# Fetching the experts' token rows by number instead of multiplying by one-hot tables

### What is the reference?

```python
eid = sel.reshape(-1)                      # top 8 of 64 experts per token
tok = jnp.repeat(jnp.arange(T), K)
oh = jax.nn.one_hot(eid, E, dtype=jnp.int32)
pos = jnp.sum(jnp.cumsum(oh, axis=0) * oh, axis=-1) - 1
valid = pos < CAP                          # CAP = 64
slot = jnp.where(valid, pos, CAP)
xin = jnp.zeros((E, CAP + 1, Hd), x.dtype).at[eid, slot].set(x[tok])
inp = xin[:, :CAP]
h = silu(einsum('ech,ehi->eci', inp, wg)) * einsum('ech,ehi->eci', inp, wu)
out = einsum('eci,eih->ech', h, wd)        # H = 256, I = 96
...
vals = NVFP4_LUT[idx]                      # codes of the second layer's MLP
vals = vals.reshape(N, K // block, block) * scales[:, :, None]
```

### What was edited?

The normed rows of each tile are stored as they are to a table in memory (`token_rows`). The one-hot tables are written in fp16 and multiplied by one column that holds each token's number, so that TensorE yields the number of the token in each slot; VectorE turns these into indices, and GpSimd's queue gathers the rows from the table, two transfers of 128 rows for each group, into one of three buffers. TensorE transposes the gathered rows. Tables and numbers run up to four groups ahead, gathers three. The split into halves is gone. Apart from that, the scales of each load of codes come in one transfer (two for the down matrix) instead of eight.

```diff
+    hrows = nc.dram_tensor("token_rows", (T * P, DM), f32, kind="Internal").ap()
...
+        idx = [at(small + 984 + 2 * i, 2).bitcast(u32) for i in range(4)]
+        token_id, row_id = at(small + 992, T // 2).bitcast(f16), at(small + 996, 1)
...
-        h_hi = [at((A1 + 360, XB + 5120)[t // 4] + DM * (t % 4), DM) for t in range(T)]
-        spot = [at(A0 + 7168 + 2048 * i, T, 2 * P) for i in range(2)]
-        negpos = at(XB, T, E)
+        spot = [at(A0 + 7168 + 1024 * i, T * P).bitcast(f16).rearrange("p (q t c e) -> p q t c e", q=2, c=CAP, e=2) for i in range(2)]
+        places_c = at(XB + 6656, CAP).bitcast(f16).rearrange("p (c e) -> p c e", e=2)
+        negpos = at(XB, T * E // 2).bitcast(f16).rearrange("p (t e) -> p t e", e=E)
+        xg = [at((A1 + 360, A1 + 872, XB + 5120)[i], 2, DM) for i in range(3)]
...
+        IDS_BANK = [(5, 4, 7)[g] if g < 3 else 4 + (g + 1) % 2 for g in range(NG)]
         EARLY = T - 2
...
                 if which < 2:
                     src, scales = ((gpk, gsc), (upk, usc))[which]
                     sp.dma_start(pk[i].bitcast(i32), src[:, c * QC:(c + 1) * QC]).then_inc(pk_loaded[i], 16)
-                    for r in range(8):
-                        sp.dma_start(sc[i][16 * r:16 * r + 16, :], scales[r:r + 1, c * QC:(c + 1) * QC].to_broadcast([16, QC])).then_inc(pk_loaded[i], 16)
+                    sp.dma_start(sc[i], scales[:, c * QC:(c + 1) * QC].unsqueeze(1).to_broadcast([8, 16, QC])).then_inc(pk_loaded[i], 16)
                 else:
                     sp.dma_start(pk[i].bitcast(i32).rearrange("p (a b) -> p a b", b=DM), dpk[:, 2 * c:2 * c + 2, :]).then_inc(pk_loaded[i], 16)
                     blocks = dsc.rearrange("(a r) b -> r a b", r=8)
-                    for r in range(8):
-                        sp.dma_start(sc[i][16 * r:16 * r + 16, :].rearrange("p (a b) -> p a b", b=DM),
-                                     blocks[r:r + 1, 2 * c:2 * c + 2, :].to_broadcast([16, 2, DM])).then_inc(pk_loaded[i], 16)
-
-            for q, tile, early in ((0, 1, True), (1, 2, True), (2, 2, True), (3, 3, True), (4, 1, False),
-                                   (5, 2, False), (7, 4, False), (8, 5, False)):
-                sp.wait_ge(st_mm if early else yT_mm, tile)
+                    for a in range(2):
+                        sp.dma_start(sc[i][:, a * DM:(a + 1) * DM], blocks[:, 2 * c + a, :].unsqueeze(1).to_broadcast([8, 16, DM]))\
+                            .then_inc(pk_loaded[i], 16)
...
+            def store_tokens(t):
+                sp.wait_ge(h2_ready, t + 1)
+                sp.dma_start(hrows[t * P:(t + 1) * P, :], h[:, t, :]).then_inc(rows_stored, 16)
+
+            for q, tile in ((0, 1), (1, 2), (2, 2), (3, 3)):
+                sp.wait_ge(st_mm, tile)
                 load_pair(q)
...
+            load_pair(8)
+            store_tokens(3)
+            store_tokens(4)
             sp.wait_ge(csrow_mm, T)
             load_pair(6)
+            for t in range(5, T):
+                store_tokens(t)
...
                     sp.wait_ge(down_mm, 14)
-                    sp.wait_ge(xgT_mm, NG)
+                    sp.wait_ge(ids_mm, NG)
...
-            for t in range(T):
-                pool.wait_ge(rowsT_mm, T + t + 1)
-                if t >= 4:
-                    pool.wait_ge(st_mm, 4)
-                pool.tensor_copy(rounded(h_hi[t]), h[:, t, :]).then_inc(pool_chain, 1)
-                pool.wait_ge(pool_chain, T + t + 1)
-                pool.tensor_tensor(rounded(h[:, t, :]), h[:, t, :], rounded(h_hi[t]), ALU.subtract).then_inc(halves_ready, 1)
-
             def store_rows(g):
                 pool.wait_ge(ob_ready, g + 1)
                 pool.dma_start(yex[4 * CAP * g:4 * CAP * (g + 1), :].rearrange("(q p) c -> p q c", p=P), ob[g % 3])\
                     .then_inc(ob_stored[g % 3], 16)
 
-            for g in range(NG):
-                store_rows(g)
+            def gather_tokens(g):
+                pool.wait_ge(idx_ready, g + 1)
+                if g >= 3:
+                    pool.wait_ge(xgT_mm, g - 2)
+                for i in range(2):
+                    pool.indirect_dma_start(xg[g % 3][:, i, :], None, hrows, bass.IndirectOffsetOnAxis(idx[g % 4][:, i:i + 1], 0),
+                                            bounds_check=T * P - 1, oob_is_err=False).then_inc(xg_loaded[g % 3], 16)
+
+            pool.wait_ge(rows_stored, 16 * T)
+            for g in range(3):
+                gather_tokens(g)
+            for g in range(NG + 1):
+                if g + 3 < NG:
+                    gather_tokens(g + 3)
+                if g >= 1:
+                    store_rows(g - 1)
 
...
-            def spot_parts(g, tiles, lo, hi):
-                for i in range(lo, hi):
-                    ins = dve.tensor_tensor(rounded(spot[g % 2][:, tiles, CAP * i:CAP * (i + 1)]), over(negpos[:, tiles, 4 * g + i], CAP),
-                                            under(minus_c, tiles.stop - tiles.start), ALU.is_equal)
+            def spots(g, lo, hi):
+                for q in range(2):
+                    wanted = negpos[:, lo:hi, 4 * g + 2 * q:4 * g + 2 * q + 2].unsqueeze(2).to_broadcast([P, hi - lo, CAP, 2])
+                    ins = dve.tensor_tensor(spot[g % 2][:, q, lo:hi], wanted, places_c.unsqueeze(1).to_broadcast([P, hi - lo, CAP, 2]),
+                                            ALU.is_equal)
                 return ins
-
-            first, rest_of = slice(0, EARLY), slice(EARLY, T)
...
+            link(dve.tensor_scalar(minus_c, rows_s[:, 24:88], -NOWHERE, 1.0 / CAP, ALU.add, ALU.mult))
+            dve.tensor_copy(places_c, over(minus_c, 2))
+            link(dve.tensor_reduce(row_id, tri_strict, AX, ALU.add))
+            link(dve.tensor_scalar(row_id, row_id, -1.0, NOWHERE + P - 1.0, ALU.mult, ALU.add))
+            dve.tensor_scalar(token_id, rows_s[:, 24:24 + 2 * T:2], -1.0, row_id, ALU.mult, ALU.add)
...
                 if s == T:
+                    dve.wait_ge(yT_mm, T - 2)
+                    spots(0, 0, EARLY)
+                if s == T + 1:
                     dve.wait_ge(yT_mm, T - 1)
-                    spot_parts(0, first, 0, 4).then_inc(early_spots, 1)
-                if s == T + 1:
-                    spot_parts(1, first, 2, 4).then_inc(early_spots, 1)
+                    spots(1, 0, EARLY)
 
...
-            def spots(g):
-                if g >= 2:
-                    dve.wait_ge(xgT_mm, g - 1)
-                for i in range(4):
-                    ins = dve.tensor_tensor(rounded(spot[g % 2][:, :, CAP * i:CAP * (i + 1)]), over(negpos[:, :, 4 * g + i], CAP),
-                                            under(minus_c, T), ALU.is_equal)
-                ins.then_inc(spot_ready, 1)
+            def all_spots(g):
+                dve.wait_ge(ids_mm, g - 1)
+                spots(g, 0, T).then_inc(spot_ready, 1)
+
+            def indices(g):
+                dve.wait_ge(ids_mm, g + 1)
+                if g >= 4:
+                    dve.wait_ge(xgT_mm, g - 3)
+                dve.tensor_scalar(idx[g % 4], bank[IDS_BANK[g]][:, 256:258], T * P - 1.0, None, ALU.min).then_inc(idx_ready, 1)
 
             for g in range(2):
-                spot_parts(g, rest_of, 0, 4).then_inc(spot_ready, 1)
+                spots(g, EARLY, T).then_inc(spot_ready, 1)
+            all_spots(2)
+            indices(0)
+            indices(1)
+            all_spots(3)
+            indices(2)
...
-                if g + 2 < NG:
-                    spots(g + 2)
+                if g + 3 < NG:
+                    indices(g + 3)
+                if g + 4 < NG:
+                    all_spots(g + 4)
                 dve.wait_ge(sg_ready, g + 1)
...
-            def rows_of(g, j, t, last):
-                for part in (h_hi[t], h[:, t, :]):
-                    ins = pe.matmul(bank[g % 2][:, 2 * P * j:2 * P * (j + 1)], rounded(part[:, j * P:(j + 1) * P]), rounded(spot[g % 2][:, t, :]),
-                             start=j == 0 and t == 0 and part is h_hi[t], stop=t == last and part is not h_hi[t], skip_group_check=True)
-                return ins
-
-            def early_rows(g, j):
-                if j == 0:
-                    pe.wait_ge(halves_ready, EARLY)
-                    pe.wait_ge(lmax_ready, EARLY)
-                    pe.wait_ge(L_ready, T)
-                    pe.wait_ge(early_spots, g + 1)
-                for t in range(EARLY):
-                    rows_of(g, j, t, T - 1)
-
             for s in range(T + 3):
-                if s == T + 1:
-                    early_rows(0, 0)
                 if s + 1 < T:
...
+            def token_ids(g):
+                pe.wait_ge(spot_ready, g + 1)
+                for i in range(2):
+                    for t in range(T):
+                        slots = spot[g % 2][:, i, t].rearrange("p c e -> p (c e)")
+                        ins = pe.matmul(bank[IDS_BANK[g]][:, 256 + i:257 + i], slots, token_id[:, t:t + 1],
```

(70 more changed lines are left out.)

### Where does the old version spend its time?

One profiled execution on the slowest core, in us unless ns is written; L12 is line 12 of the kernel. 1 busy time (PEld: TensorE's weight loads), 2 busy tenths in 40 slices (PEclk: granted clock), 3 DMA queues, 4 the chain that ended last, 5 costly groups with the idle time before them and its releaser, 6 DMA issues.

```text
span 669.9 us, 10108 instructions
## 1 busy us (share of the span) xinstructions
PE 585.9 (87%) x3395; PEld 454.9 (68%) x3408; DVE 467.2 (70%) x999; ACT 316.7 (47%) x967; POOL 164.8 (25%) x228
## 2 busy tenths in 40 slices
PE   2899799978997999594669999999998899989995
PEld 0554466667886888382557777778776788878884
DVE  5847768777999998536886898798555557653444
ACT  1764366642322333203599999999975311111110
POOL 1124801020100010167744214000004356400000
PEclk9899899998998999686779999999999999999999
DMA  8200150300365999933335145000000000000000
GB/s 304 104 1 0 36 162 16 106 1 2 116 187 151 289 287 288 343 90 96 93 62 60 29 41 64 1 1 0 1 1 1 0 1 1 1 31 2 1 1 31
DMA packets 23362, 50.33 MB, mean 75 GB/s; under 512 B 5520, under 2 KB 8720, under 8 KB 22800
## 3 DMA queue, kind: packets, MB, share of 16 engines
q1 hardware_dynamic: 18960, 37.10, 17.9%
q0 software_dynamic: 4352, 12.59, 9.2%
HBM read 44.43 MB, written 5.24 MB: 74 GB/s over the span
## 4 chain that ended last, share of the span: by engine, by line
PE 56%; DVE 20%; ACT 14%; issue 5%; DMA 4%; SPq 1%; ACTq 0%; DVEq 0%
PE bank L1869 13%; PE bank L1845 7%; ACT arena L738 4%; PE bank L1320 3%; DVE spot L1055 3%; PE bank L1499 3%; PE bank L1515 3%; PE bank L1578 2%; PE bank L1688 2%; PE bank L1743 2%; PE bank L1464 2%; DMA arena<-in_w 2%; ACT arena L520 2%; ACT arena L709 1%; PE bank L1629 1%
## 5 line engine op out<-in xcount | busy, mean ns | idle before, releaser
L844 ACT ACTIVATE arena<-bank 128x512 f32<-128x512 f32 x32 | 19.2, 599 | 115.8 <-PE bank L1869 115.8
L1291 DVE TENSOR_TENSOR arena<-arena,bank 128x512 f32<-128x512 f32 x32 | 22.0, 687 | 60.4 <-ACT arena L844 60.4
L1515 PE MATMUL bank<-spot,h_hi 128*128 128x256 f32 x224 | 56.5, 292 | 5.8 <-DVE spot L1055 5.7
L446 POOL TENSOR_TENSOR low<-arena,gu_hi 128x128 fp32r<-128x128 f32 x56 | 26.0, 495 | 124.1 <-DVE dn_hi L1240 124.1
L1515 PE MATMUL bank<-spot,h 128*128 128x256 f32 x224 | 54.9, 285 | 0.0
L1515 PEld LDWEIGHTS bank<-spot,h_hi 128*128 128x128 f32 x224 | 43.2, 193 | 11.5 <-DVE spot L1055 11.1
L1869 PE MATMUL bank<-h_hi,low 128*128 128x512 f32 x128 | 50.4, 393 | 0.0
L1869 PE MATMUL bank<-h_hi,gu_hi 128*128 128x512 f32 x112 | 44.7, 399 | 1.8 <-issue 0.9
L1869 PE MATMUL bank<-h_low,gu_hi 128*128 128x512 f32 x112 | 44.4, 396 | 0.0
L429 POOL DMA_INDIRECT arena<-expert_out,arena x32 | 32.7, 1022 | 46.0 <-DVE arena L1147 23.1
L575 ACT ACTIVATE arena<-bank,arena 128x256 f32<-128x256 f32 x32 | 16.3, 560 | 58.5 <-PE bank L1515 55.2
(11 more groups left out here) (322 smaller groups left out, 1662.2 us busy)
## 6 DMA issues: line engine op xcount, KB each, us to landing
arena<-in_wgu SPq DMA_DIRECT2D x32, 384.0 KB, 4.2
arena<-in_wd SPq DMA_DIRECT2D x32, 192.0 KB, 5.2
expert_out<-arena POOLq DMA_DIRECT2D x16, 256.0 KB, 5.4
arena<-in_w SPq DMA_DIRECT2D x1, 2048.0 KB, 10.1
arena<-in_wmod SPq DMA_DIRECT2D x1, 1536.0 KB, 14.6
arena<-in_w_in SPq DMA_DIRECT2D x1, 1288.0 KB, 8.5
arena<-in_x SPq DMA_DIRECT2D x1, 1024.0 KB, 5.4
arena<-in_wmod SPq DMA_DIRECT2D x1, 1024.0 KB, 11.5
```

What stands on the lines that cost most here:

```text
L446: pool.tensor_tensor(rounded(w[:, j, cols]), w[:, j, cols], rounded(gu_hi[i][:, a, j]), ALU.subtract)
L844: act.activation(gl[n % 3], bank[2 * (n % 3)][:, :], ACT.Gelu_apprx_tanh).then_inc(gl_ready, 1)
L1291: link(dve.tensor_tensor(it[n % 3], gl[n % 3], bank[2 * (n % 3) + 1][:, :], ALU.mult))
L1515: ins = pe.matmul(bank[g % 2][:, 2 * P * j:2 * P * (j + 1)], rounded(part[:, j * P:(j + 1) * P]), rounded(spot[g % 2][:, t, :]), start=t = ...
```

### What were the times without the change?

| | |
|---|---|
| median of 3 executions | 673.79 us (672.9 to 674.56) |
| span of the profiled execution | 669.9 us, mean granted clock 0.950 |
| PE / DVE / ACT / POOL busy | 585.9 / 467.2 / 316.7 / 164.8 us |
| one-hot matmuls, line 1515 | 2 x 224, 56.5 and 54.9 us busy |
| spot writes, line 1055 | 56, 34.9 us busy |
| hardware DMA queue (q1) | 37.10 MB, 17.9% of 16 engines |
| DMA over the span | 50.33 MB, mean 75 GB/s |

### Did it help?

New time over old: 1.0304, so slower.

The changed kernel takes 693.48 us (690.49 to 696.14), against 674.17 us (672.9 to 674.75) for the kernel before in the same rounds: a ratio of 1.0304, with a 95% interval from 1.0271 to 1.0336. By the medians it is 19 us slower, by the ratio some 20 us. The profiled execution has a span of 688.7 us and a mean granted clock of 0.892.

A forecast was written before the change was run, and what follows sets the result against it. It took TensorE, VectorE and the DMA queues as all nearly full while codes are decoded. Terms of -5.5, +3, -5, -4 and +7 us came to about -5 us, giving 667 us, range 650 to 684.

The forecast's parts named there:

- the strongest way to a slower kernel: Expert stage: gathers cost all 20 us, VectorE's relief buys nothing, waiting TensorE falls to half clock; about 686 us; slower 0.26.
- the gathers at 20 us: DMA queues in the expert stage: 4.2 MB of gathers cost some 20 us of the engines, part fitting in gaps.
- The relief of the engines: Expert stage, per group of four experts: TensorE loses about 2.1 us of work and VectorE about 0.8 us.
- The first five groups, -5.5 us: Start of the expert stage, taken as bound by VectorE: 5 x 1.1 us saved.
- The other eleven groups, +3 us with the gathers: Rest of the expert stage: the gathers' cost and VectorE's gain nearly cancel, leaving +3 us.
- VectorE's gain at 11 x 0.8: Other eleven groups: VectorE's saving of about 0.8 us a group, set against the gathers.
- The scales in one transfer, about -5 us: Last loads of codes: seven issues of 0.49 us each leave the sync queue on the chain, about -5 us.
- The start, +7 - 4 = +3 us: Before group 0: comparison, index, two gather issues, landing and transposes add 7 us; one-hot matmuls leaving the first layer's end save 4.

### Why was the prediction wrong?

I forecast 667 us (650 to 684) and a faster kernel. It takes 693.5 us, ratio 1.0304. Two steps of the sum failed: the scales in one transfer were to save 5 us and cost 8.7, and the start of the expert stage was to come 3 us later and came 10.4 us later. What was given as the strongest way to a slower kernel, gathers paid in full on full queues while the engines' relief buys nothing (686 us), is right on the relief. It left out the scale transfers, and it priced the gathers at 20 us, where leaving them all out brought 12.2 us.

**Main cause.** Besides the experts' weights, the stage loads packed codes with their scales, which VectorE decodes, and at its end w1, which TensorE waits for. From the third load of codes on, the stage is paced by these loads and not by TensorE or VectorE. In the kernel before, the chain still ran through work of TensorE and VectorE up to 252 us, but with that work cut the loads took as long. The change added work for these loads and a longer way into the stage. Undone one after the other, the three costs lead back to the old time. The changed kernel took 693.5 us; with the scales in eight transfers again, 684.8 us; without 13 of the 16 groups' gathers as well, 678.7 us; without any gather, 672.6 us. The last two compute on old rows or on zeros, so they serve as measurements only. The kernel before took 674.2, 672.9 and 672.0 us in the rounds of these kernels. So by medians the single scale transfers cost 8.7 us, the 13 gathers 6.1 us, and the gathers of the first three groups, with the indices and the landing that the stage waits for, 6.1 us. These figures are known to some 3 us only, and the order matters: with the scales still in one transfer, leaving out the 13 gathers brought 11.4 us, and going back to eight transfers after that 3.4 us. The traces show where the time lies:

| kernel | first gate and up matmul at | from there to the third load of codes | from there to w1's landing | w1 landed |
|---|---|---|---|---|
| before | 167.6 | 37.5 | 79.5 | 284.6 |
| changed | 178.0 | 37.9 | 87.9 | 303.8 |
| changed, scales in eight transfers | 179.5 | 34.2 | 82.7 | 296.4 |
| the same, 13 groups not gathered | 177.8 | 34.2 | 78.5 | 290.5 |
| the same, nothing gathered | 171.7 | 34.3 | 78.9 | 284.9 |
| changed, 13 groups not gathered | 177.8 | 34.2 | 83.6 | 295.6 |

Which part of the loads sets the pace is not separated. Without gathers the DMA share is 0.99, but at 282 GB/s, where 298 was reached with gathers; and with eight scale transfers to a load the sync queue's issues fill 60.3 of the 66.3 us up to w1's issue. No run had few issues and all DMA engines at once, or more than two buffers for the codes.

**The relief of the engines.** I expected TensorE to lose 2.1 us a group and VectorE about 0.8 us. That came: a group's comparisons fell from 2.49 to 1.2 to 1.3 us, and the early groups' period from 7.0 to 5.9 us in the kernels where no gather was late. But from the third load of codes to w1's landing the kernel without gathers needs 78.9 us and the one before 79.5 us, at 282 and 286 GB/s and a DMA share of 0.99 and 0.97. The early groups' gain of 3.2 us pays for most of the later start of that kernel (171.7 instead of 167.6 us), and nothing is left.

**The first five groups, -5.5 us.** In the changed kernel the stretch from the first gate and up matmul to the third load of codes took 37.9 us, and 37.5 before. In the same kernel with the scales in eight transfers it took 34.2 us, -3.3 us. What took the gain back was a gather that was issued at 187.4 us, behind loads of weights and codes, and whose rows landed 9.48 us later, while the fifth group waited. With eight scale transfers the same gather was issued at 188.9 us and held nothing up: its rows were transposed at 194.1 us. The sync queue was then issuing scales, from 187.6 to 192.6 us, and sent the next weights only behind them.

**The other eleven groups, +3 us with the gathers.** The net came out, by luck: with the scales in eight transfers the stretch behind the third load of codes took 82.7 us instead of 79.5, +3.2 us. Its two parts were both priced too high: VectorE's gain at 11 x 0.8, some 9 us, and so the gathers at some 12 us. The engines' relief was worth 0.6 to 1.0 us there (78.9 and 78.5 us against 79.5), and the gathers cost 4.2 us (82.7 against 78.5 us; 4.3 us with the scales in one transfer), for 8 x 0.26 = 2.1 MB, which at 285 GB/s would be 7.4 us. The other 5.2 of the 8.4 us that the changed kernel lost there belong to the single transfers. That its rate equals the old one (285 and 286 GB/s, 2.3 MB more) hides this, since the same bytes ran at 298 GB/s with eight transfers.

**The scales in one transfer, about -5 us.** The sign was wrong. Alone in the kernel before, the single transfers made it 3.8 us slower (ratio 1.0050, 1.0027 to 1.0074); in the changed kernel, where a late gather comes with them, they cost 8.7 us. The saved issues did not bring the loads forward. In the kernel before with single transfers, w1 was issued at 270.4 us instead of 270.2, although the sync queue's issues fell from 62 to 31 us. With two scale transfers, a load of the down matrix was down 10.1 us after its first issue; with eight, 9.5 us. The saved issues turned into a longer landing. Besides, the queues ran slower: 279 instead of 286 GB/s in the kernel before, 285 instead of 298 in the changed one.

The packet counts point to a cause. The hardware queue has 18960 packets with eight transfers and 17552 with one, at the same 37.10 MB, and 20112 against 18704 at 38.15 MB with the change: 1408 fewer both times. 96 transfers became 16. If each transfer adds one packet for every DMA engine that it uses, and the old ones used 16, the new ones use 8: 96 x 16 - 16 x 8 = 1408, where 16 engines would give 1280. The Trainium skill ("DMA: Bandwidth & Descriptors", "Why a DMA increments its semaphore by 16 and not by 1") states that the number of engines is the largest up to 16 that divides both sides' slowest dimension of a size other than 1. By that rule it is 8 for a source of 8 rows repeated 16 times, and the packets here agree. That half the engines carry the scales is thus supported by counts; that this is what lowers the rate was not tried by itself. The order of the loads is a rival: one issue in place of eight also sends the next weights earlier, beside the scales.

**The start, +7 - 4 = +3 us.** Measured: 10.4 us. Two of them were there ahead of the last comparison, for which the sum had no term; 1.3 us of it are four new VectorE operations in front of the mixer's loop. From the end of the last tile's places to the first gate and up matmul it was 3.2 us before and 11.7 us after. The one-hot matmuls that left this path were only 2.9 us. The new chain had not two but four gather issues in it, 1.3 us apart, since TensorE transposes group 1's rows ahead of group 0's gate and up; the last of the four landed 2.78 us after its issue. The lower clock then cost the first group another 1.2 us, behind the start: TensorE was nearly idle in 165 to 175 us (1.86 of 10 us busy), at a granted clock of 0.50, the lower level of 1.2 GHz, so that the 16 gate and up matmuls took 2.78 us instead of 1.54. The same window before:

```profile
165.00:175.00 10.00, 9.56 (x86) 8.53 (x88) 8.72 (x20) 3.76 (x9) 0.00 (x0) 1.00 0.00 0
```

The Trainium skill ("TensorE: Matmul & The Clock Gate", "What's actually happening") calls the throttled state the default that activity releases. The trace agrees: 0.50 after near idleness and 0.65 in the next 10 us, with TensorE 9.26 us busy, against 1.00 before. In the rest of the stage the lower clock (0.66 instead of 0.90 behind the third load of codes) cost nothing that shows: the kernel without gathers ran at 0.76 there and was as fast as the one before.

### What carries over to other kernels?

Where a stage's DMA share reads 1.0, engines that look full beside it need not be the limit: here TensorE and VectorE did 15.7 and 11.3 us less in the stretch, and it became 0.6 us shorter. Price added bytes and saved engine time separately, since a right net can hide two wrong parts. Before merging transfers, look at the time from the first issue to the last landing, and not at the number of issues; the packet count tells whether the merged form still spreads as the old one did. A lookup that goes through comparison, matmul, index, gather and transpose needs its first groups started well ahead, or the stage begins late by the whole chain.

### What did the runs show that I had not expected?

- One transfer of a load's scales with the same bytes as eight lowered the queues' rate from 298 to 285 GB/s, and from 286 to 279 GB/s in the kernel before, with 1408 packets fewer.
- A gather that lands 2.78 us after its issue on nearly idle queues took 9.48 us behind loads of weights and codes. Its issues stand 1.3 us apart on GpSimd.
- By medians two costs were larger together than apart: the single transfers cost 3.8 us in the kernel before, 3.4 us with 13 groups not gathered (682.1 against 678.7 us), and 8.7 us with all gathers. The traces show a smaller difference: w1 lands 5.1 us later with 13 groups not gathered and 7.4 us later with all. Behind the third load of codes the single transfers cost 5.1 and 5.2 us; what comes on top is the one late gather ahead of it, 3.7 us, less a start that happened to come 1.5 us earlier.
- With eight scale transfers to a load the sync queue was close to full (60.3 of 66.3 us in the kernel without gathers). Halving its work in the kernel before did not issue w1 any earlier.
